# Two tiles at a time into the convolution of a Mamba layer, with W_in stationary

## The chip, the cores and the metric

One core of a Trainium2 chip runs the whole kernel. The metric is the time of one execution in device microseconds; three executions of the kernel before took 3190.46, 3191.35 and 3180.9 us, the median is 3190.46. The engines are TensorE (PE), VectorE (DVE), ScalarE (ACT), GpSimd (POOL) and SyncE (SP); each works through its own list of instructions in order, and semaphores tie the lists together. PEld is PE's loading of weights.

## The reference

A sequence of 4096 tokens of width 512 in float32 goes through two layers, each followed by a residual and a layer norm. The first is a Mamba-2 block, the second a mixture of 4096 single-row experts that are looked up by product keys.

```
zxbcdt = u @ W_in                       # 512 -> z 1024 | xBC 1280 | dt 16
xBC = silu(conv_b + sum_i shift(xBC, 3 - i) * conv_w[i])     # 4 taps over time
x, B, C = split(xBC, [1024, 1152]);  dt = softplus(dt + dt_bias)
y = ssd(x * dt, -exp(A_log) * dt, B, C) + x * D              # scan over time
y = rmsnorm(y * silu(z)) * norm_scale
x1 = layernorm(u + y @ W_out)
h = silu(x1 @ W_up.T + b_up) @ W_down.T + b_down             # 512 -> 2048 -> 256
indices, scores = product_key_topk(h @ W_q.T, keys)          # 8 heads x 8 experts
z = silu((h . down_embed[indices]) * softmax(scores))
out = layernorm(x1 + sum_k z_k * up_embed[indices_k])
```

## The kernel before, in words

The tokens are cut into 32 tiles of 128. Every tile goes through the Mamba layer, the up- and down-projection and the choice of experts, and then through 64 gathered rows per token. POOL issues one indirect DMA for each of the 64 places (L279): 128 rows of 768 numbers, the first 256 for the dot product with h, the last 512 for the weighted sum. The rows land in a ring of 13 buffers; a gather waits until the row that had its buffer 13 places earlier has been used.

The order is written out by hand, one list per engine, in a function `tile(i, first, ahead)` on each. It weaves three things together: the second layer of tile i, the first layer of tile i + 1 (`ahead`), and the gathered rows. The 64 rows stand in 22 groups (`GROUPS`, L59), each letter naming who weighs a row: D is DVE (L1166, into bank 3), P is PE (a diagonal matrix of the coefficients, made by ACT at L666, times the row at L508). Groups 0 to 3 of a tile (`new`) run at the end of its own `tile`, groups 4 to 21 (`old`) in the next one. The dots are all DVE's (L1152), the coefficients ACT's (L657); DVE weighs a row two groups after its dot.

The convolution's input for tile i + 1 is made at the start of `tile(i)`. PE multiplies u's 128 tokens, stationary, with 1280 columns of W_in in three parts (`xbc_proj`, L332 to 344); ACT copies them to `seg` (`xbc_copy`); PE transposes ten blocks (`turn_xbc`, L346 to 356), so that the channels stand on the partitions; ACT (`inputs`, L683 to 693) copies them to `raw` and writes the last tap and the bias to `xc`. DVE adds the other three taps, one instruction of 128 columns for each of the ten channel blocks and each tap (`convolve`, L990 to 999). ACT takes the silu over all (`conv_silu`), and `history` keeps the last three columns for the next tile. On PE and ACT all this stands ahead of, or between, the transpose of x1 (`turn_x1`) and the up-projection (L465). On DVE the taps stand between groups 4 and 13.

At the end of `tile(i)` PE runs, after group 19, `state_in` (L428, the new part of the scan's state), then the transposes of y (L434), which wait for DVE's last product on y (L1036), then the output projection in two halves (L444), with old rows before it and new rows behind. DVE there runs softmax, groups 0 and 1, `new_state` (L1043, waits for `state_in`), group 2, the sum and norm of the previous tile (`back_sum`, `back_norm`), group 3, the residual (L1053) and the first layer's norm, whose last instruction (L1064) writes x1 and lets the next `tile` begin. The add of b_down on DVE (`private`, L1070) writes h.

Before the first tile the time steps of all tiles are made in four blocks (`dt_proj`, `turn_dt`, `copy_dt`, `raw_dt`) from u's blocks, which lie in the ring's memory; the softplus of blocks 1 to 3 (`softplus(1)`) stands on DVE between tile 0's norm and `tile(0)`. SP loads u transposed (`ut`) and u for each tile and stores the result.

Of the kernel before, what the change touches and what calls it, by code (L numbers as in the profile page):

```python
# [20 lines left out]
U32 = mybir.dt.uint32  # L21
# [26 lines left out]
PARTS = 3  # L48
# [26 lines left out]

def rows_of(g, kind):
    return [k for k in range(FIRST[g], FIRST[g + 1]) if KINDS[k] == kind]

def build(nc, uT, u, W_in, W_out, W_upT, W_downT, W_q, keysT, embed, consts, iota8, conv_w, conv_b,  # L80
          dt_bias, A_log, D_cols, norm_cols, b_up, b_down, out):
    with ExitStack() as ctx:
# [3 lines left out]
        def sem(name):  # L86
# [10 lines left out]
        xskip = sb("xskip", [P, KX, P])  # L97
# [13 lines left out]
        ut = sb("ut", [P, D])  # L111
        h = sb("h", [P, DP])
        raw = sb("raw", [P, KC, TAPS - 1 + P])
        h1 = sb("h1", [P, 2, BANK])
        xc = sb("xc", [P, KC, P])
# [12 lines left out]
        v1 = sb("v1", [P, NG, TOP])  # L128
        i1 = sb("i1", [P, NG, TOP], U32)
        v2 = sb("v2", [P, EH, TOP])  # L130
        place = sb("place", [P, 2, EH, TOP], U32)
# [6 lines left out]
        acc = sb("acc", [P, 2, D])  # L138
        zp = sb("zp", [P, PICKS])
        raised = sb("raised", [P, EH, TOP])  # L140
        coef = sb("coef", [P, PICKS])
# [6 lines left out]
        uT_v = ut[:, :].rearrange("p (k c) -> p k c", k=KD)  # L148
        prob_v = prob[:, :, :].rearrange("p n k -> p (n k)")
# [3 lines left out]
        yT = xdec  # L153
        h1T = seg
        u_tok = zs[:, D:DI]
# [5 lines left out]
        total, obuf = acc[:, 0, :], acc[:, 1, :]  # L161
# [3 lines left out]
        Y_BANKS, ST_BANKS, YT_BANKS, OP, XBC_BANKS = (6, 7), (4, 1), (2, 0), 6, (7, 2, 0)  # L165
        X1T, UP_BANKS, DOWN, HT, SIM_BANKS, SUM = 6, (4, 1, 7, 2), 6, 6, (7, 6), 5
        running = bank[3]

        XR_BANKS = (4, 1, 4)
# [5 lines left out]
        u_stage = [stage[:, a:a + DTB * D].rearrange("p (t k c) -> p t k c", t=DTB, k=KD) for a in (WQ_END, 0)]  # L175
# [3 lines left out]
        dt_stage = [acc[:, 1, :], x1[:, :]]  # L179
        soft_buf = {0: [acc[:, 0, n * P:(n + 1) * P] for n in range(3)],  # L180
                    1: [acc[:, 0, 0:3 * P], acc[:, 1, 0:3 * P], diag_c[:, 0:3, :].rearrange("p a b -> p (a b)")]}
# [19 lines left out]
        hist_ok, raw_ok, tap_ok, xc_ok, z_ok, am_ok, e_ok, dec_ok = (  # L201
            sem(n) for n in ("hist_ok", "raw_ok", "tap_ok", "xc_ok", "z_ok", "am_ok", "e_ok", "dec_ok"))
        xr_mm, xr_ok, skip_ok = sem("xr_mm"), sem("xr_ok"), sem("skip_ok")
# [15 lines left out]
        def _(sp):  # L219
            def load_u_block(b):  # L220
                sp.dma_start(u_stage[b % 2], uT[b * DTB:(b + 1) * DTB].rearrange("t p (k c) -> p t k c", k=KD))\
                    .then_inc(ublk_in[b % 2], 16)
# [14 lines left out]
            def load_ut(i):  # L237
                sp.wait_ge(z_mm, 2 * i)
                sp.dma_start(ut[:, :], uT[bass.ds(i, 1)].rearrange("t p c -> p (t c)")).then_inc(ut_in, 16)
# [5 lines left out]
            def store(t):  # L245
                sp.wait_ge(o_ok, t + 1)
                sp.dma_start(out[bass.ds(t, 1)].rearrange("t p c -> p (t c)"), obuf).then_inc(out_done, 16)

            load_ut(1)
            load_u(1)  # L250
            load_ut(2)
            for i in range(2, NT - 1):
                load_u(i)
                load_ut(i + 1)
                store(i - 2)
            load_u(NT - 1)
            store(NT - 3)
            store(NT - 2)
# [4 lines left out]
        def _(pool):  # L263
# [19 lines left out]

            gathers(0, 0, True)
# [6 lines left out]
        def _(pe):  # L291
# [11 lines left out]
            def dt_proj(b):  # L303
# [4 lines left out]
                for half in range(2):  # L308
                    for k in range(KD):
                        m = pe.matmul(bank[dt_banks[half]][0:NH, :].rearrange("p (t c) -> p t c", t=DTB // 2),  # L310
                                      w_in[:, k, DPROJ - NH:DPROJ],
                                      u_stage[b % 2][:, half * DTB // 2:(half + 1) * DTB // 2, k, :],
                                      start=(k == 0), stop=(k == KD - 1))
                    m.then_inc(dt_mm, 1)
# [17 lines left out]
            def xbc_proj(i, first, part):  # L332

                if part == 0:
                    pe.wait_ge(ut_in, 16 * i + 16)
                if part == 2:
                    pe.wait_ge(xr_ok, 3 * i + 1)
                elif not first:
                    pe.wait_ge(st_ok, 2 * i - 1 + part)
                lo, hi = part * BANK, min(part * BANK + BANK, CONV)  # L340
                for k in range(KD):
                    m = pe.matmul(bank[XR_BANKS[part]][:, 0:hi - lo], uT_v[:, k, :], w_in[:, k, DI + lo:DI + hi],  # L342
                                  start=(k == 0), stop=(k == KD - 1))
                m.then_inc(xr_mm, 1)

            def turn_xbc(i, first, part):  # L346

                pe.wait_ge(xr_ok, 3 * i + part + 1)
                if not first:
                    if part == 0:  # L350
                        pe.wait_ge(y_ok, 2 * i)
                    else:
                        pe.wait_ge(yT_ok, 2 * i)
                for c in range(4 * part, min(4 * part + 4, KC)):
                    m = pe.transpose(bank[XBC_BANKS[part]][:, (c % 4) * P:(c % 4 + 1) * P], seg[:, c, :], ident)
                m.then_inc(xbc_mm, 1)

            def z_proj(i, b):
                if b == 0:
                    pe.wait_ge(tap_ok, PARTS * (i + 1))  # L360
                for k in range(KD):
                    m = pe.matmul(bank[Z_BANKS[b]][:, :], uT_v[:, k, :], w_in[:, k, b * BANK:(b + 1) * BANK],  # L362
# [11 lines left out]
            def turn_x(i):  # L374
                pe.wait_ge(xc_ok, i + 1)
                for c in range(KX):
                    if c % 4 == 0:
                        pe.wait_ge(e_ok, 4 * i + 1 + c // 4)
                    m = pe.transpose(bank[XT_BANKS[c // 4]][:, (c % 4) * P:(c % 4 + 1) * P], xc[:, c, :], ident)
# [3 lines left out]
                pe.transpose(bank[MISC][:, 0:P], xc[:, KX, :], ident)  # L383
                pe.matmul(bank[MISC][:, P:2 * P], xc[:, KX, :], xc[:, KX + 1, :], start=True, stop=True)
# [5 lines left out]
            def y_off(i, first):  # L390
# [5 lines left out]
                for b in range(2):  # L396
                    if b == 1:
                        pe.wait_ge(dec_ok, 4 * i + 4)
                    m = pe.matmul(bank[YOFF_BANKS[b]][:, :], xc[:, KX + 1, :], state[:, b * BANK:(b + 1) * BANK],
# [24 lines left out]
            def state_in(i):  # L424
                pe.wait_ge(dec_ok, 4 * i + 4)
                for b in range(2):
# [28 lines left out]
            def up_proj(i, b, first, ahead):  # L455
# [6 lines left out]
                elif ahead:  # L462
                    pe.wait_ge(tap_ok, PARTS * (i + 1) + b - 1)
# [49 lines left out]
            def tile(i, first, ahead):  # L513
# [37 lines left out]
                key_scores(i, 1)  # L551
                if ahead:
# [28 lines left out]
            xbc_proj(0, True, 0)  # L581
            xbc_proj(0, True, 1)
            xbc_proj(0, True, 2)
            turn_xbc(0, True, 0)
            turn_xbc(0, True, 1)
# [782 lines left out]
```

## Time and profile before

| | |
|---|---|
| executions | 3190.46, 3191.35, 3180.9 us |
| profiled execution | span 3168.2 us from its first to its last instruction; its own time is not listed apart from the three above |
| PE | 2818.4 us busy, 89% of the span (weight loads 1501.1) |
| DVE | 2783.2 us, 88% |
| ACT | 2105.8 us, 66% |
| POOL | 2098.0 us, 66%, of which the 2048 gathers 2096.7 |
| gathers' queue | 805.44 MB, 76.5% of 16 DMA engines' span |
| TensorE clock granted | 0.956 on the mean |

Busy PE time is modelled, as matmuls overlap; it is not PE at its peak. Idle time of an engine costs something only where another engine waits for it. A float32 product stands in the trace as two MATMUL instructions.

### The profile page before, as it was taken

What the parts mean: (1) busy time and instruction counts of PE and PEld (TensorE: products, weight loads), DVE (VectorE), ACT (ScalarE), POOL (GpSimd) and SP (SyncE); (2) the same over time, 40 slices, a digit from 0 to 9 for tenths busy, and PEclk for the clock granted to TensorE, in tenths of its full rate; (3) what the DMA queues carried; (4) which work ended last, traced back from release to release, by engine and by line L of the source; (5) the groups of instructions that cost most, each with busy time, mean ns of one, the idle gap of its engine ahead of it and who ended that gap; (6) DMA issues with size and microseconds to landing.
All of it is one profiled execution on the core that took longest, in us unless ns stands there. A gap on an engine that the chain in (4) does not pass through costs nothing.

```text
span 3168.2 us, 39919 instructions
## 1 busy us (share of the span) xinstructions
PE 2818.4 (89%) x9216; PEld 1501.1 (47%) x9216; DVE 2783.2 (88%) x10160; ACT 2105.8 (66%) x6641; POOL 2098.0 (66%) x2056
## 2 busy tenths in 40 slices
PE   7998999999899999999999999899899999998963
PEld 4444455545454545444445444444445454444431
DVE  3488999999989899999999899898999999898987
ACT  4476766767776667776666677666676666677642
POOL 0067666677667677666667767667766666766676
PEclk9999999999999999999999999999999999999986
DMA  8078888888888788888888888888888888888888
GB/s 289 16 265 277 276 270 269 274 283 289 275 270 267 261 282 293 279 281 269 269 275 300 263 277 280 265 268 291 270 278 275 271 275 290 282 279 275 269 296 280
DMA packets 189837, 856.45 MB, mean 270 GB/s; under 512 B 36192, under 2 KB 39392, under 8 KB 189088
## 3 DMA queue, kind: packets, MB, share of 16 engines
q0 software_dynamic: 163840, 805.44, 76.5%
q1 hardware_dynamic: 19104, 34.87, 3.2%
q10 hardware_dynamic: 6656, 13.60, 1.2%
q8 instruction: 73, 1.20, 0.1%
q14 instruction: 164, 1.34, 0.1%
HBM read 845.38 MB, written 8.39 MB: 269 GB/s over the span
## 4 chain that ended last, share of the span: by engine, by line
PE 57%; POOL 11%; DVE 10%; DMA 10%; ACT 6%; issue 6%; SPq 0%; DVEq 0%; ACTq 0%; POOLq 0%
PE bank L465 14%; POOL ring L279 11%; DMA ring<-embed,idx 10%; PE bank L508 8%; PE bank L362 7%; PE bank L481 6%; PE bank L342 5%; DVE bank L1166 4%; PE bank L496 4%; PE bank L444 3%; PE bank L371 3%; ACT xc L691 3%; DVE ring L1152 2%; PE bank L472 2%; ACT raw L688 1%
## 5 line engine op out<-in xcount | busy, mean ns | idle before, releaser
L279 POOL DMA_INDIRECT ring<-embed,idx x2048 | 2096.7, 1024 | 1057.9 <-issue 544.3
L1166 DVE SCALAR_TENSOR_TENSOR bank<-ring,coef,bank 128x512 f32<-128x512 f32 x1312 | 990.8, 755 | 7.4 <-issue 0.2
L1152 DVE SCALAR_TENSOR_TENSOR ring<-ring,hcur 128x256 f32<-128x256 f32 x2048 | 827.1, 423 | 185.7 <-DMA ring<-embed,idx 182.6
L508 PE MATMUL bank<-ring,diag_c 128*128 128x512 f32 x1344 | 668.8, 628 | 119.6 <-ACT diag_c L666 103.9
L657 ACT ACTIVATE coef<-prob,zp 128x1 f32<-128x1 f32 x2048 | 459.1, 293 | 456.1 <-DVE ring L1152 454.9
L465 PE MATMUL bank<-w_up,zs 128*128 128x512 f32 x1024 | 490.4, 630 | 69.2 <-ACT zs L779 65.8
L508 PEld LDWEIGHTS bank<-ring,diag_c 128*128 128x128 f32 x1344 | 246.6, 199 | 385.8 <-issue 224.9
L465 PEld LDWEIGHTS bank<-w_up,zs 128*128 128x128 f32 x1024 | 200.7, 201 | 329.7 <-issue 238.6
L997 DVE SCALAR_TENSOR_TENSOR xc<-raw,taps,xc 128x128 f32<-128x128 f32 x960 | 266.0, 351 | 53.8 <-ACT xc L691 53.8
L342 PE MATMUL bank<-w_in,ut 128*128 128x512 f32 (+1 forms) x768 | 285.1, 524 | 4.4 <-ACT seg L679 4.3
L666 ACT ACTIVATE diag_c<-cst,coef 128x128 f32<-128x128 f32 x672 | 234.8, 394 | 49.4 <-PE bank L508 38.9
L444 PE MATMUL bank<-w_out,xdec 128*128 128x512 f32 x512 | 241.5, 627 | 1.4 <-ACT xdec L761 1.3
L786 ACT ACTIVATE h<-bank 128x512 f32<-128x512 f32 x128 | 76.2, 595 | 234.4 <-PE bank L465 234.4
L481 PE MATMUL bank<-w_down,seg 128*128 128x256 f32 x1024 | 231.6, 379 | 0.0
L362 PE MATMUL bank<-w_in,ut 128*128 128x512 f32 x512 | 226.7, 596 | 4.4 <-ACT xc L691 4.4
L342 PEld LDWEIGHTS bank<-w_in,ut 128*128 128x128 f32 x768 | 144.2, 190 | 152.4 <-issue 125.3
L481 PEld LDWEIGHTS bank<-w_down,seg 128*128 128x128 f32 x1024 | 189.6, 190 | 23.1
L1152 DVE DVE_READ_ACCUMULATOR ring<-ring,hcur 128x1 f32 x2048 | 175.2, 86 | 0.0
L444 PEld LDWEIGHTS bank<-w_out,xdec 128*128 128x128 f32 x512 | 105.6, 208 | 146.3 <-issue 125.8
L362 PEld LDWEIGHTS bank<-w_in,ut 128*128 128x128 f32 x512 | 97.8, 191 | 127.6 <-issue 127.6
L712 ACT ACTIVATE seg<-cst,cur 128x128 f32<-128x128 f32 x512 | 155.6, 390 | 0.0
L792 ACT ACTIVATE seg<-bank,bup 128x128 f32<-128x128 f32 x512 | 145.8, 373 | 14.1 <-PE bank L472 14.1
(147 smaller groups left out, 3685.1 us busy)
## 6 DMA issues: line engine op xcount, KB each, us to landing
ring<-embed,idx POOLq DMA_INDIRECT x2048, 4.6
ring<-uT SPq DMA_DIRECT2D x4, 2048.0 KB, 14.3
ut<-uT SPq DMA_DIRECT2D x32, 256.0 KB, 6.5
zs<-u SPq DMA_DIRECT2D x32, 256.0 KB, 5.7
out<-acc SPq DMA_DIRECT2D x32, 256.0 KB, 4.7
w_up<-W_upT ACTq DMA_DIRECT2D x1, 4096.0 KB, 12.7
w_in<-W_in ACTq DMA_DIRECT2D x1, 2560.0 KB, 17.0
w_in<-W_in ACTq DMA_DIRECT2D x1, 2048.0 KB, 21.5
```

The source lines that it names most:

```text
L279: pool.indirect_dma_start(out=ring[:, k % RING, :], out_offset=None, in_=embed, in_offset=bass.IndirectOffsetOnAxis(ap=idx[:, half, k:k + ...
L342: m = pe.matmul(bank[XR_BANKS[part]][:, 0:hi - lo], uT_v[:, k, :], w_in[:, k, DI + lo:DI + hi], start=(k == 0), stop=(k == KD - 1))
L362: m = pe.matmul(bank[Z_BANKS[b]][:, :], uT_v[:, k, :], w_in[:, k, b * BANK:(b + 1) * BANK], start=(k == 0), stop=(k == KD - 1))
L444: m = pe.matmul(bank[OP][:, :], yT[:, c * P:(c + 1) * P], w_out[:, c, :], start=(c == 0), stop=(c == KX - 1))
L465: m = pe.matmul(bank[UP_BANKS[b]][:, :], x1T[:, k, :], w_up[:, k, b * BANK:(b + 1) * BANK], start=(k == 0), stop=(k == KD - 1))
L481: m = pe.matmul(bank[DOWN][:, 0:DP], h1T[:, c, :], w_down[:, c, :], start=(c == 0), stop=(c == KU - 1))
L508: m = pe.matmul(bank[SUM][:, :], diag_c[:, (len(PE_ROWS) * t + n) % DIAGS, :], ring[:, k % RING, DP:ROW], start=(n == 0), stop=(n == len(P ...
L657: m = act.activation(coef[:, k:k + 1], prob_v[:, k:k + 1], ACT.Silu, scale=zp[:, k:k + 1])
L666: act.activation(diag_c[:, (len(PE_ROWS) * t + n) % DIAGS, :], ident, ACT.Copy, scale=coef[:, k:k + 1]).then_inc(diag_ok, 1)
L997: m = dve.scalar_tensor_tensor(out=xc[:, c, :], in0=raw[:, c, j:j + P], scalar=taps[:, c, j:j + 1], in1=xc[:, c, :], op0=ALU.mult, op1=ALU ...
L1152: m = dve.scalar_tensor_tensor(out=ring[:, k % RING, 0:DP], in0=ring[:, k % RING, 0:DP], scalar=1.0, in1=hcur[:, :], op0=ALU.mult, op1=ALU ...
L1166: dve.scalar_tensor_tensor(out=total if n == len(DVE_ROWS) - 1 else running[:, :], in0=ring[:, k % RING, DP:ROW], scalar=coef[:, k:k + 1], ...
```

## The change

- u transposed is laid out and loaded for a pair of tiles (256 tokens). `x_part(j, part)` makes the convolution's input of pair j in five parts of two channel blocks: W_in's columns are stationary, the 256 tokens move, and the result already has the channels on the partitions. `xbc_proj`, `turn_xbc` and `xbc_copy` go.
- `raw` and `xc` hold 256 tokens; ACT's `inputs`, the silu, and DVE's taps work on 256 columns, once a pair. `history` moves behind the silu.
- Parts 0 and 1 of the next pair run at the end of even tiles ("early"), parts 2 to 4 at the start of odd tiles ("late"); the taps all run in odd tiles.
- In even tiles `state_in` moves behind the first half of the output projection, and waits for ACT's `inputs` of parts 0 and 1, which use the same banks.
- To make room, `v1`, `v2`, `i1` and `place` lie in `xdec`, `yT` in `seg`, `coef` in `zp`, `xskip` in `raw`, and the result is normed and stored in place in `total`; waits are added for that (`idx_ok`, `y_mm`, `out_done`).
- Block 3 of the time steps and `softplus(1)` move into `tile(0)`: PE's part behind the key scores, DVE's behind the experts' numbers, and the first gathers wait for it.

The diff, cut to its core. PE, the functions and then `tile`:

```diff
+            def x_part(j, part):
                 if part == 0:
+                    pe.wait_ge(ut_in, 16 * j + 16)
+                for n in range(2):
+                    c = DI + (2 * part + n) * P
+                    for k in range(KD):
+                        m = pe.matmul(bank[X_BANKS[part]][:, n * W2:(n + 1) * W2], w_in[:, k, c:c + P], uT_v[:, k, :],
+                                      start=(k == 0), stop=(k == KD - 1))
                 m.then_inc(xbc_mm, 1)
...
-            def state_in(i):
+            def state_in(i, early):
                 pe.wait_ge(dec_ok, 4 * i + 4)
+                if early:
+                    pe.wait_ge(tap_ok, PARTS * (i + 1) // 2 + EARLY)
...
-                if ahead:
-                    xbc_proj(i + 1, False, 0)
-                    xbc_proj(i + 1, False, 1)
-                    xbc_proj(i + 1, False, 2)
-                    turn_xbc(i + 1, False, 0)
-                    turn_xbc(i + 1, False, 1)
-                    turn_xbc(i + 1, False, 2)
+                late = ahead and i % 2 == 1
+                early = i % 2 == 0 and i // 2 + 1 < NJ
+                if late:
+                    x_part((i + 1) // 2, 2)
+                    x_part((i + 1) // 2, 3)
                 turn_x1(i)
+                if late:
+                    x_part((i + 1) // 2, 4)
                 old(4, 5, 6)
...
                 key_scores(i, 1)
+                if first:
+                    dt_proj(3)
+                    turn_dt(3)
...
                 old(18, 19)
+                if early:
+                    x_part(i // 2 + 1, 0)
+                elif ahead:
+                    state_in(i + 1, False)
                 if ahead:
-                    state_in(i + 1)
                     turn_y(i + 1)
+                if early:
+                    x_part(i // 2 + 1, 1)
                 old(20, 21)
                 if ahead:
                     out_proj(i + 1, False, 0)
                 new(0)
+                if early:
+                    state_in(i + 1, True)
                 if ahead:
                     out_proj(i + 1, False, 1)
                 new(1, 2, 3)
```

ACT, `inputs` and the end of `tile`; in odd tiles its start has `inputs` of parts 2, 3 and 4 before `old(4)`, `turn_x1` and `old(6)`:

```diff
+            def inputs(j, part):
+                at = bank[X_BANKS[part]]
+                c0 = 2 * part
+                if part == 0 and j > 0:
+                    act.wait_ge(hist_ok, j)
+                    act.wait_ge(y_mm, 2 * j)
+                act.wait_ge(xbc_mm, PARTS * j + part + 1)
+                act.activation(raw[:, c0:c0 + 2, TAPS - 1:], at[:, :].rearrange("p (a c) -> p a c", a=2), ACT.Copy)
+                for n in range(2):
+                    m = act.activation(xc[:, c0 + n, :], at[:, n * W2:(n + 1) * W2], ACT.Identity,
+                                       bias=cbias[:, c0 + n:c0 + n + 1], scale=taps[:, c0 + n, TAPS - 1:TAPS])
                 m.then_inc(tap_ok, 1)
...
                     state_decay(i + 1, range(NH // 2))
+                if early:
+                    inputs(i // 2 + 1, 0)
+                if ahead:
                     state_decay(i + 1, range(NH // 2, NH))
                     turn_y(i + 1)
+                if early:
+                    inputs(i // 2 + 1, 1)
                 new(0, 1)
```

DVE, `convolve` and the first part of the taps' places in `tile`; the 15 steps go on in the same way, two after each group up to 9, one after 10, 11 and `private`:

```diff
-                for c in range(4 * part, min(4 * part + 4, KC)):
-                    m = dve.scalar_tensor_tensor(out=xc[:, c, :], in0=raw[:, c, j:j + P], scalar=taps[:, c, j:j + 1],
+                for c in range(2 * part, 2 * part + 2):
+                    m = dve.scalar_tensor_tensor(out=xc[:, c, :], in0=raw[:, c, j:j + W2], scalar=taps[:, c, j:j + 1],
                                                  in1=xc[:, c, :], op0=ALU.mult, op1=ALU.add)
...
+                old(4)
+                taps_of(0, 1)
+                old(5)
+                taps_of(2, 3)
...
                 numbers(i)
+                if first:
+                    raw_dt(3)
+                    softplus(1)
                 if ahead:
                     scaled_x(i + 1)
```

## Rows read from the trace of the kernel before

**Rows 1.** Waits, whole run: engine, line, waited for: us in total, times, longest
```profile
POOL ring L279 <- PE bank L508: 301.2, 142, 4.4
DVE ring L1152 <- DMA ring<-embed,idx: 182.6, 242, 3.4
PE bank L434 <- DVE xdt L1036: 107.7, 31, 5.5
ACT zs L722 <- PE bank L362: 86.7, 33, 2.8
```
**Rows 2.** Chain of waits, the tile at 1504: start us, us, what
```profile
1502.39 8.59 PE bank L342 x24
...
1516.43 8.83 PE bank L465 x16
...
1536.46 5.20 PE bank L481 x24
...
1541.68 0.44 DVE h L1070
...
1563.92 1.02 POOL ring L279
```
**Rows 3.** Timeline, DVE, end of L1064 and start of L1070, tiles 2, 29, 31
```profile
278.44 0.55 DVE L1064 TENSOR_SCALAR xdt<-xdt,mv,sm 128x512 f32<-128x512 f32 x1
...
316.06 0.42 DVE L1070 TENSOR_TENSOR h<-bank,bdown 128x256 f32<-128x256 f32 x1 [0.57 <-PE bank L481]
...
2823.05 0.55 DVE L1064 TENSOR_SCALAR xdt<-xdt,mv,sm 128x512 f32<-128x512 f32 x1
...
2858.98 0.42 DVE L1070 TENSOR_TENSOR h<-bank,bdown 128x256 f32<-128x256 f32 x1 [0.68 <-PE bank L481]
...
3011.55 0.55 DVE L1064 TENSOR_SCALAR xdt<-xdt,mv,sm 128x512 f32<-128x512 f32 x1
...
3044.17 0.42 DVE L1070 TENSOR_TENSOR h<-bank,bdown 128x256 f32<-128x256 f32 x1
```
**Rows 4.** Windows from x1 to h: window, length, busy us (count) by engine, PE clock, DMA
```profile
1504.25:1541.68 37.43, 35.20 (x120) 20.28 (x118) 32.86 (x109) 22.04 (x75) 27.39 (x28) 0.95 0.87 291
3012.10:3044.18 32.08, 27.79 (x90) 16.10 (x90) 26.13 (x80) 15.30 (x57) 24.43 (x26) 0.90 0.91 318
```
**Rows 5.** Timeline, DVE, weighing, dot, weighing, ten taps
```profile
1520.69 0.75 DVE L1166 SCALAR_TENSOR_TENSOR bank<-ring,coef,bank 128x512 f32<-128x512 f32 x1
1521.35 0.42 DVE L1152 SCALAR_TENSOR_TENSOR ring<-ring,hcur 128x256 f32<-128x256 f32 x1
...
1521.69 0.75 DVE L1166 SCALAR_TENSOR_TENSOR bank<-ring,coef,bank 128x512 f32<-128x512 f32 x1
...
1530.16 2.71 DVE L997 SCALAR_TENSOR_TENSOR xc<-raw,taps,xc 128x128 f32<-128x128 f32 x10
```
**Rows 6.** Timeline, PE, up-projection's first half in tile 31
```profile
3018.89 7.03 PE L465 MATMUL bank<-w_up,zs 128*128 128x512 f32 x16
```
**Rows 7.** Timeline, PE and DVE, end of the tile at 1504
```profile
1583.52 1.09 PE L434 MATMUL bank<-cst,xdt 128*128 128x128 f32 x8 [3.03 <-DVE xdt L1036]
1584.45 1.02 PE L508 MATMUL bank<-ring,diag_c 128*128 128x512 f32 x2
1585.67 7.13 PE L444 MATMUL bank<-w_out,xdec 128*128 128x512 f32 x16 [0.19 <-ACT xdec L761]
...
1589.40 1.28 DVE L1043 TENSOR_TENSOR state<-state,bank 128x512 f32<-128x512 f32 x2
...
1596.42 0.75 DVE L1053 SCALAR_TENSOR_TENSOR xdt<-bank,sm,zs 128x512 f32<-128x512 f32 x1
```
**Rows 8.** Timeline, PE and DVE, start: z and up-projection of tile 0, block 3's softplus
```profile
48.96 8.80 PE L362 MATMUL bank<-w_in,ut 128*128 128x512 f32 x16 [4.38 <-ACT xc L691]
...
117.58 8.62 PE L465 MATMUL bank<-w_up,zs 128*128 128x512 f32 x16 [3.41 <-issue]
...
103.89 0.29 DVE L942 TENSOR_TENSOR steps<-bank,small 128x128 f32<-128x128 f32 x1 [5.45 <-PE bank L322]
...
116.78 0.36 DVE L972 TENSOR_SCALAR steps<-acc 128x384 f32<-128x384 f32 x1
```

More of the change, by code:

```diff
@@ L47 @@
 KX = DI // P
-PARTS = 3
+PARTS = 5
+NJ = NT // 2
+W2 = 2 * P
+EARLY = 2
 KU = DC // P
@@ L73, in signal_of @@
     return PE_GRPS.index(max(g for g in PE_GRPS if FIRST[g] <= k)) + 1
+TAP_ORDER = [(p, j) for of in ((0, 1), (2, 3, 4)) for j in range(TAPS - 1) for p in of]
+TAP_AT = {pj: n for n, pj in enumerate(TAP_ORDER)}
+NTAP = len(TAP_ORDER)
 def rows_of(g, kind):
@@ L137, in build @@
         hcur = sb("hcur", [P, DP])
-        acc = sb("acc", [P, 2, D])
+        total = sb("total", [P, D])
         zp = sb("zp", [P, PICKS])
         raised = sb("raised", [P, EH, TOP])
-        coef = sb("coef", [P, PICKS])
+        coef = zp
         diag_c = sb("diag_c", [P, DIAGS, P])
@@ L152, in build @@
         y = xdt
-        yT = xdec
         h1T = seg
+        yT = seg[:, 0:KX, :].rearrange("p a b -> p (a b)")
         u_tok = zs[:, D:DI]
@@ L246, in store @@
                 sp.wait_ge(o_ok, t + 1)
[L247 to L258, printed above, removed]
+                sp.dma_start(out[bass.ds(t, 1)].rearrange("t p c -> p (t c)"), total[:, :]).then_inc(out_done, 16)
+            for i in range(NT):
+                if i % 2 == 0 and i // 2 + 1 < NJ:
+                    load_ut(i // 2 + 1)
+                if i + 1 < NT:
+                    load_u(i + 1)
+                if i > 0:
+                    store(i - 1)
             store(NT - 1)
@@ L579, in tile @@
                 new(1, 2, 3)
[L581 to L585, printed above, removed]
-            turn_xbc(0, True, 2)
+            for part in range(PARTS):
+                x_part(0, part)
             pe.wait_ge(wz_in, 16)
@@ L597, in _ @@
             turn_dt(1)
-            state_in(0)
+            state_in(0, False)
             dt_proj(2)
@@ L830, in new @@
                         coefs(i, g)
-                if ahead:
-                    history(i + 1)
+                late = ahead and i % 2 == 1
+                early = i % 2 == 0 and i // 2 + 1 < NJ
+                if late:
+                    inputs((i + 1) // 2, 2)
                 old(4)
-                if ahead:
-                    xbc_copy(i + 1, 0)
-                    xbc_copy(i + 1, 1)
-                    xbc_copy(i + 1, 2)
-                    inputs(i + 1, 0)
+                if late:
+                    inputs((i + 1) // 2, 3)
+                turn_x1(i)
                 old(5)
-                if ahead:
-                    inputs(i + 1, 1)
-                turn_x1(i)
+                if late:
+                    inputs((i + 1) // 2, 4)
                 old(6)
-                if ahead:
-                    inputs(i + 1, 2)
                 save_x1(i, first)
@@ L866, in tile @@
                 old(13)
+                if first:
+                    soft_parts(1)
+                if late:
+                    conv_silu((i + 1) // 2)
                 if ahead:
-                    conv_silu(i + 1)
                     masked_steps(i + 1, range(3 * NH // 4, NH), False)
@@ L898, in tile @@
                 new(3)
-            for b in range(3):
-                xbc_copy(0, b)
-            for b in range(3):
-                inputs(0, b)
+            for part in range(PARTS):
+                inputs(0, part)
             masked_steps(0, range(NH), True)
@@ L1287, in _ @@
             time_steps(0)
-            for j in range(TAPS - 1):
-                for part in range(PARTS):
-                    convolve(0, j, part)
+            for part, j in TAP_ORDER:
+                convolve(0, j, part)
             dve.wait_ge(w_out_in, 16)
```

180 lines of the change are left out of this document (72 added, 108 removed).

## The prediction

> **What bounds the kernel now.** I read the engine shares first: PE and DVE are both near 88%, POOL at 66%, so no share names a bound. The waits say more [rows 1]: POOL's gathers wait 301 us for PE's row sums, DVE waits 183 us for gathered rows, PE 108 us for y. The reader is to see three engines waiting for each other, none of them the bound all the time. So next the chain of waits over one tile [rows 2]. From x1 (the first layer norm, end of L1064) it runs on PE: x-projection 8.59 us, up-projection from 1516.43, down-projection to DVE's add of b_down (L1070, "h" below), then scores, z and prefix sums, also PE. From 1563.92 it is gathers and their landings, and the tile's end, from y onward, is DVE work without a gap. A tile lasts (3011.55 - 278.44)/29 = 94.2 us from x1 to x1. From x1 to h it takes 37.1 us in the first tile I count (316.06 less 278.99) and 35.4 in the last (2858.98 less 2823.60); the mean of the 28 tiles between is 36.6 [rows 3].
>
> The last tile, 31, is a test that the trace already holds. Nothing is ahead of it, so its stretch from x1 to h has no x-projection, no convolution input and no tap. It takes 3044.17 - 3012.10 = 32.1 us [rows 3], and h waits there for no PE: DVE has been waiting for gathers. POOL issues 26 gathers in 32.08 us, 1.23 us each, against 28 in 37.43, 1.34 each, in the tile at 1504 [rows 4].
>
> **The change, part by part.** *PE.* Per pair of tiles it drops 20 transposes and the round trip over ACT's copies; 40 products of 256 columns replace 16 of 512 and 8 of 256. Each is two instructions, 80 in all. The down-projection has the same shape: 24 in 5.20 us, 0.217 each, weight loads hidden [rows 2]. So a pair pays 17.3 us; five parts of 3.46 us, two in the even tile's end and three at the odd tile's start.
>
> *Even tile, x1 to h.* No part and no tap lies there, as in tile 31. I take 32.1 plus 0.2 for the time steps, which tile 31 lacks: 32.3, or 4.3 us less. The other end: only what POOL waits for PE in the stretch goes, about 1.6 us less, while the gathers keep their 1.34 us; tile 31 is the nearer row.
>
> *Odd tile, x1 to h.* DVE carries all taps of the pair. Its own work up to h is 28 dots of 0.34 us and 23 weighings of 0.66 [rows 5], 24.7 us, and 0.2 for the time steps. 14 of the 15 tap steps come before h, two instructions each. One on 128 columns costs 0.27 us (10 in 2.71); 256 columns does not occur. Its bounds are 0.27 and the 0.66 of the 512-column weighing; I take the straight line between, 0.40, which lies by the 0.34 of the 256-column dot. 28 x 0.40 = 11.2, so h at 36.1 against 36.6; I count 0.4 us less, leaving a little for waits. At the bounds, h would come at 34.4 (then the gathers hold it) or 43.4. PE is no rival here: three parts, old rows and the up-projection from 9.7 us after x1 give the down-projection's end near 33.5. ACT's copies for the pair (5 + 10 instead of 6 + 6 + 20 instructions) lie beside this; if they held up x1's transpose, the 2.6 us from PE's 33.5 to DVE's 36.1 cover it. The convolution's silu on ACT, now 2560 columns in odd tiles, costs a good 1 us more there; the gates behind it wait 86.7/33 = 2.6 us for z [rows 1], and that hides it.
>
> *From h to the end of the tile* PE's order is unchanged: h, scores, z, sums, then gathers. I carry the two gains through unshortened.
>
> *Even tile, end.* Two parts go in on PE. Part 0 takes the slot where PE waits 3.03 us for y [rows 7] and is free: the waits view gives 107.7 us of that in 31 tiles [rows 1]. Part 1 is not free, because state_in, which had run before y, now stands behind it. From y's transposes at 1583.52: 0.93 us for them, 3.46 for part 1, 0.86 for one old row, 3.44 for half the output projection (7.13 for both), 0.86 for the first half of state_in: 1593.1. DVE's new_state (L1043) began at 1589.40 [rows 7]; its second half gets its input at 1594.0 and ends at 1594.6 instead of 1590.7, 3.9 us late. Behind it on DVE stand two gathered groups, the back sum, the residual and x1, an unbroken run that only 0.2 us of gather wait shortens: +3.7 us on x1. state_in also waits for ACT's inputs of both parts; behind it on PE stand half the output projection and the new rows. Part 1 ends at 1587.9, its three ACT instructions take some 1.6 us, PE is at state_in at 1592.2: no wait. The output projection ends at 1597.4, before the residual (1596.42 now) wants it at 1600.1. The new rows follow 3.5 us later than now; POOL's next gather waits for them, but x1 moves by 3.7, so nothing is added. The ends are 0, if those 3.7 us only replace waits for gathers, and 3.7 plus a stretch at half clock (below).
>
> *Buffers and queues.* v1, i1 and the others in xdec, coef in zp, yT in seg: each new wait (idx_ok before end_decay, y_mm before yT, out_done before the last weighing) is for work done some us earlier in the same tile order. SP's loads of ut come half as often with twice the bytes, a tile before their use; store and total have a whole tile. I cost all of it at nothing, and up to a landing of a few us in a tile if a store were late.
>
> *Start.* Pair 0 needs 17.3 us of PE before z instead of the 8.86 us, transposes and copies that end at 48.96 [rows 8]; z moves by about 4.6, back by 1.8 since PE no longer pauses before it (8.80 us at half clock there, against 7.03); 0.7 for the wider silu and taps, and x1 of tile 0 comes 3.5 us later. Tile 0's up-projection, at 117.58 now behind block 3 and the x-projection, starts 1.8 us after x1, some 12 us earlier in all. But the softplus (DVE 103.89 to 117.14, 13.3 us [rows 8]) now stands between tile 0's numbers and tile 1's scaled x, on the path. -12.3 + 13.3 + 3.4 (the stall at tile 0's end) = +4.4.
>
> **The sum.** Even tiles 2 to 28: 14 x (-4.3 + 3.7) = -8.4. Odd tiles 1 to 29: 15 x (-0.4) = -6.0. Tile 30, early gain without its price: -4.3. Start: +4.4. Total -14.3 on the span of 3168.2, 3153.9. The execution's own time is not listed beside that span; the median of 3190.5 lies 22.3 above it and the lowest run 12.7. I keep 22.3: **3176 us**.
>
> The page on TensorE's clock speaks against this change. What the rows show first: with clock 1.00 sixteen instructions of the up-projection take 7.03 us (tile 31), and 8.83 in the tile at 1516, whose stretch ran at a mean clock of 0.95: 1.8 us for one fall [rows 2, 4, 6]. The Trainium skill, TensorE: Matmul & The Clock Gate (HAM oscillation), says that an engine left idle between bursts goes back to half clock and the next burst starts cold. By it each pause that the change opens costs such a stretch: at the even tile's start, where PE now has nothing from the last new rows to x1 (there tile 31 disagrees: it pauses and its up-projection runs at 7.03), and at the 2 us that remain before y. Only the second is on the path; it is the second rival.
>
> **Rivals.** (1) *The stall at new_state is mostly hidden*: DVE waits 183/31 = 5.9 us a tile for gathers, and while it stalls POOL runs ahead. If half is got back, 14 x 1.9 = 26 us less: 3150. Against it: between new_state and the next h in the odd tile DVE's work alone fills the time, so there are hardly waits to replace. (2) *Slower: state_in comes later still.* It stands behind part 1 and half the output projection, all on the path. With one stretch at half clock the even tile's stall is 5.5 instead of 3.7, 14 x 1.8 = 25 us more: 3201; with two, 3226. It decides from about 4.7 us of stall, where all gains are eaten. For it: PE still pauses before y there. Against: part 0 fills most of the 3.03 us. (3) *The odd tile's gathers slip*: 11.9 us of taps instead of 8.1 in one stretch. The pace with taps is 0.10 us a gather worse than without [rows 4], 2.9 us over 28; 3.8/8.1 of that again is 1.3, and h comes at 37.9: 15 x 1.7 = 25 more, 3201. The Trainium skill, SBUF: State Buffer (who interferes with whom), would have it so: a DVE instruction with two SBUF inputs shuts out a GpSimd instruction that reads SBUF.
>
> **How the numbers follow.** Forecast 0.48 (3165 to 3190: two thirds of it clearly faster), rival 1 0.15, rival 2 0.22, rival 3 0.15. A measurement of this kernel tells about 0.3%, 9.6 us, from no change: faster below 3181, slower above 3200. Faster 0.33 + 0.15 = 0.48; same 0.15 + 0.07 + 0.08 = 0.30; slower 0.22. The range 3143 to 3215 leaves out the far ends of rivals 1 and 2 and the tap cost's upper bound, which would give 3270.
>
> **What would show it.** Right: in even tiles x1 to h near 32.3 and L1043 held by PE's state_in some 4 us; in odd tiles h held by DVE, not PE; taps at 0.40 us; POOL near 1.25 us a gather in even stretches. Wrong: even tiles still at 36 us to h; L1043 with no wait; an odd tile above 38; tile times that do not alternate at all.

## The result and the profile after

The changed kernel takes 3215.76 us (median; 3201.09 to 3220.85), the one before 3190.9 beside it (3180.9 to 3195.54): a ratio of 1.0081, with a 95% interval of 1.0058 to 1.0104. It is slower by 0.8%, where 3176 had been the forecast, with 3165 to 3190 as its likeliest range. A second session gave 1.0061 (1.0038 to 1.0083).

The profiled execution after has a span of 3214.4 us and takes 3216.27: about 1.8 us lie around a span, so the profiled execution of before (span 3168.2, some 3170 us in all) was quicker than any of the six timed beside it. The two spans differ by 46 us where the medians differ by 25, so the table below shows the losses larger than they are on the mean. The repeated profiles below gave 3182.7 and 3192.8.

Means over the tiles 2 to 29, from the starts and ends in the two timelines, in us after x1 (the end of the first layer norm); "scores" is how long the 8 instructions of key_scores took:

```
                        before          after
                      even    odd     even    odd
x1 to x1             94.43  94.02    96.55  95.02
down-projection ends 36.76  36.35    31.20  33.53
h begins             36.83  36.38    33.46  36.06
scores                3.60   3.60     4.51   4.72
y_off ends           61.37  60.93    59.33  62.28
y complete           78.64  78.14    76.67  79.73
new_state ends       85.61  85.15    88.24  86.66
```

h comes 3.4 us earlier in the even tile and 0.3 in the odd one, as the change was to bring about. By the end of y_off 2.0 us are left of the 3.4, and the odd tile is 1.35 late. The even tile's end then loses 4.6 us at new_state.

The first loss is seen in PE's lines. Three rows: scores before, then scores and the transposes of h after (line, engine, operation, tiles, count | busy, mean ns | idle time before it and what ended it):

```profile
L496 PE MATMUL bank<-w_key,zs 128*128 128x512 f32 x256 | 116.9, 600 | 0.5 <-ACT zs L798 0.5
```
```profile
L490 PE MATMUL bank<-w_key,zs 128*128 128x512 f32 x256 | 143.8, 714 | 0.5 <-ACT zs L788 0.5
L483 PE MATMUL bank<-cst,h 128*128 128x128 f32 x64 | 15.1, 319 | 86.6 <-DVE h L1063 86.6
```

The same products last 714 ns each instead of 600, and in front of them PE now idles 86.6 us in all for h (18.9 before, by the waits). One even tile, PE's timeline, the kernel after:

```profile
1660.70 0.44 PE L483 MATMUL bank<-cst,h 128*128 128x128 f32 x2 [2.36 <-DVE h L1063]
1660.98 1.02 PE L502 MATMUL bank<-ring,diag_c 128*128 128x512 f32 x2
1661.84 5.29 PE L490 MATMUL bank<-w_key,zs 128*128 128x512 f32 x8
```

and the windows around it (window, length, busy time by engine, granted clock, DMA):

```profile
1659.20:1661.90 2.70, 1.20 (x5) 0.72 (x6) 2.47 (x9) 1.79 (x7) 2.09 (x3) 1.00 0.94 319
1661.90:1668.20 6.30, 6.30 (x12) 2.62 (x11) 5.37 (x25) 6.16 (x22) 4.78 (x6) 0.73 0.87 303
```

PE pauses 2.36 us, runs 1.1 us of other products, and then the granted clock is 0.73 on the mean of a stretch in which PE is busy all the time: part of it at 1.2 instead of 2.4 GHz. The eight listed products take 5.29 us instead of 3.60. In the trace before none of the 28 tiles' scores is longer than 3.60 us; after, they are longer in 11 of 14 even and all 14 odd tiles.

The second loss is the one foreseen. PE, then DVE, in an even tile's end [rows 7 show the same lines before]:

```profile
1703.98 1.09 PE L428 MATMUL bank<-cst,xdt 128*128 128x128 f32 x8 [2.25 <-DVE xdt L1029]
1704.91 3.62 PE L344 MATMUL bank<-ut,w_in 128*128 128x256 f32 x16
1708.37 1.02 PE L502 MATMUL bank<-ring,diag_c 128*128 128x512 f32 x2
1709.23 3.60 PE L438 MATMUL bank<-w_out,seg 128*128 128x512 f32 x8
1712.66 1.88 PE L422 MATMUL bank<-xdec,bcb 128*128 128x512 f32 x4
...
1713.79 1.48 DVE L1036 TENSOR_TENSOR state<-state,bank 128x512 f32<-128x512 f32 x2 [4.23 <-PE bank L422]
```

Part 1 and half the output projection stand ahead of state_in (L422), and DVE waits 4.23 us for it. Over the run, in us, times and the longest:

```profile
DVE state L1036 <- PE bank L422: 70.5, 15, 6.8
```

### The profile page after: what moved, and what is told of

Its sections match the earlier page's. It is cut to its first block, busy times and chain, and to the rows that moved or that the text cites. A ratio compares the mean times of both kernels' runs of the same rounds, so it can differ in the third digit from the quotient of the medians.

```text
span 3214.4 us, 39365 instructions
## 1 busy us (share of the span) xinstructions
PE 2808.2 (87%) x9408; PEld 1571.1 (49%) x9408; DVE 2741.9 (85%) x9680; ACT 2026.0 (63%) x6339; POOL 2094.4 (65%) x2056
## 4 chain that ended last, share of the span: by engine, by line
PE 35%; DVE 27%; POOL 17%; DMA 11%; issue 9%; ACT 1%; POOLq 0%; DVEq 0%; SPq 0%; ACTq 0%
POOL ring L283 17%; DVE bank L1159 11%; DMA ring<-embed,idx 10%; PE bank L502 8%; PE bank L353 6%; DVE ring L1145 6%; DVE xc L990 5%; PE bank L438 4%; PE bank L490 4%; PE bank L362 3%; PE bank L344 3%; PE bank L428 1%; PE bank L371 1%; DVE xdt L1016 1%; PE bank L422 1%
## 5 line engine op out<-in xcount | busy, mean ns | idle before, releaser
L1159 DVE SCALAR_TENSOR_TENSOR bank<-ring,zp,bank 128x512 f32<-128x512 f32 x1312 | 982.0, 748 | 7.3
L655 ACT ACTIVATE zp<-prob,zp 128x1 f32<-128x1 f32 x2048 | 454.5, 287 | 708.6 <-DVE ring L1145 703.4
L502 PE MATMUL bank<-ring,diag_c 128*128 128x512 f32 x1344 | 699.4, 652 | 157.9 <-ACT diag_c L664 144.5
L502 PEld LDWEIGHTS bank<-ring,diag_c 128*128 128x128 f32 x1344 | 253.3, 202 | 439.4 <-issue 228.0
L344 PE MATMUL bank<-ut,w_in 128*128 128x256 f32 x1280 | 290.0, 383 | 0.0
L664 ACT ACTIVATE diag_c<-cst,zp 128x128 f32<-128x128 f32 x672 | 234.8, 394 | 48.9 <-PE bank L502 38.4
L344 PEld LDWEIGHTS bank<-ut,w_in 128*128 128x128 f32 x1280 | 243.5, 192 | 44.8 <-issue 13.9
L438 PE MATMUL bank<-w_out,seg 128*128 128x512 f32 x512 | 237.2, 612 | 1.5 <-ACT seg L751 1.5
L990 DVE SCALAR_TENSOR_TENSOR xc<-raw,taps,xc 128x256 f32<-128x256 f32 x480 | 201.0, 472 | 5.7 <-ACT xc L676 5.7
L475 PEld LDWEIGHTS bank<-w_down,seg 128*128 128x128 f32 x1024 | 189.6, 190 | 23.1
L438 PEld LDWEIGHTS bank<-w_out,seg 128*128 128x128 f32 x512 | 101.4, 200 | 135.4 <-issue 123.0
L353 PEld LDWEIGHTS bank<-w_in,ut 128*128 128x128 f32 x512 | 97.1, 190 | 123.6 <-issue 123.6
L490 PE MATMUL bank<-w_key,zs 128*128 128x512 f32 x256 | 143.8, 714 | 0.5 <-ACT zs L788 0.5
```

The lines of the kernel that those rows point to most:

```text
L344: m = pe.matmul(bank[X_BANKS[part]][:, n * W2:(n + 1) * W2], w_in[:, k, c:c + P], uT_v[:, k, :], start=(k == 0), stop=(k == KD - 1))
L353: m = pe.matmul(bank[Z_BANKS[b]][:, :], uT_v[:, k, at], w_in[:, k, b * BANK:(b + 1) * BANK], start=(k == 0), stop=(k == KD - 1))
L438: m = pe.matmul(bank[OP][:, :], yT[:, c * P:(c + 1) * P], w_out[:, c, :], start=(c == 0), stop=(c == KX - 1))
L475: m = pe.matmul(bank[DOWN][:, 0:DP], h1T[:, c, :], w_down[:, c, :], start=(c == 0), stop=(c == KU - 1))
L490: m = pe.matmul(bank[SIM_BANKS[b]][:, :], hT[:, c, :], w_key[:, c, b * BANK:(b + 1) * BANK], start=(c == 0), stop=(c == KP - 1))
L502: m = pe.matmul(bank[SUM][:, :], diag_c[:, (len(PE_ROWS) * t + n) % DIAGS, :], ring[:, k % RING, DP:ROW], start=(n == 0), stop=(n == len(P ...
```

## The experiments

**The pause before h filled.** Two products go behind the last down-projection, into a bank that is free there.

```
                 down_proj(i, 3, first, ahead)
+                for k in range(2):
+                    pe.matmul(bank[4][:, :], ident, w_up[:, k, 0:BANK], start=True, stop=True)
                 turn_h(i, ahead)
```

> Two extra 512-column products go to PE right after the last down-projection, in its pause before h (their result is used by nothing); nothing else differs from the changed kernel. Clock theory: the granted clock falls there because PE now pauses 2.3 to 2.5 us before h; with the pause filled, the scores last 3.6 us again instead of 4.52 and 4.72, h to y_off 22.7 instead of 24.0 and 24.3, the even tile 95.2 instead of 96.55, the odd 93.4 instead of 95.02: 15 x 1.3 + 15 x 1.7 = 45 us less than the changed kernel's 3216, near 3171, 0.6% under the kernel before. Rival, the excess is not the clock but the order of gathers and DVE work behind h: within 5 us of 3216. Rival, the fall only moves to the next stretch: scores 3.6 us, z or the prefix sums longer by as much, 3200 to 3216.

Measured: 3161.61 us, 0.9917 of the kernel before (0.9893 to 0.9941), some 52 us less than the changed kernel (0.9917 against 1.0081). 45 us had been expected. Scores are long in 1 tile of 28, even tiles last 94.97, odd 92.65. One even tile, PE's timeline and then a window of it:

```profile
1629.97 1.88 PE L543 MATMUL bank<-w_up,cst 128*128 128x512 f32 x4
1632.35 0.44 PE L483 MATMUL bank<-cst,h 128*128 128x128 f32 x2 [0.49 <-DVE h L1065]
1632.62 1.02 PE L502 MATMUL bank<-ring,diag_c 128*128 128x512 f32 x2
1633.48 3.60 PE L490 MATMUL bank<-w_key,zs 128*128 128x512 f32 x8
```
```profile
1633.00:1639.00 6.00, 6.00 (x15) 2.66 (x14) 5.52 (x26) 5.97 (x23) 4.48 (x6) 1.00 0.88 298
```

h itself comes no earlier (33.37 and 36.11 us after x1). Nothing but work without use was added, and the kernel is 1.6% quicker: the clock theory holds. The fall does not reappear later: from the scores' end to the end of y_off it takes 19.3 us as in the kernel before.

**State_in early.** It goes right behind y's transposes; part 1 moves behind the new rows, ACT's copies of it to the odd tile's start.

```
                 if early:
-                    x_part(i // 2 + 1, 1)
+                    state_in(i + 1, True)
                 old(20, 21)
...
                 new(0)
-                if early:
-                    state_in(i + 1, True)
                 if ahead:
                     out_proj(i + 1, False, 1)
                 new(1, 2, 3)
+                if early:
+                    pe.wait_ge(st_ok, 2 * i + 4)
+                    x_part(i // 2 + 1, 1)
```

> state_in runs right behind y's transposes, as in the kernel before; part 1 goes behind the new rows of the even tile (waiting for new_state) and ACT's copies of part 1 to the start of the odd tile. Stall theory: scan's gate to new_state takes 7 us again instead of 11.6, the even tile 92.4 instead of 96.55; the odd tile 95.0 to 96.0, since PE gets 3.5 us more at its start of which its 2.5 us pause before h takes most: 14 x 4.1 less 0 to 15 x 1, near 3160 (3155 to 3175). Rival, x1 is held by gathers anyway and the stall only replaced that wait: even tile 95.5 to 96.5, 3200 to 3216. Clock theory besides: the odd tile's scores fall towards 3.6 us, since PE no longer pauses before h there; the even tile's stay at 4.5.

Measured: 3175.33, ratio 0.9967 (0.9949 to 0.9985). The wait at new_state is gone (1.1 us in all, for ACT), the even tile lasts 91.11, the odd one 96.13. The median stands at the upper end of its range and the tile times look like the forecast, but the expectation on the clock failed: scores are long in only 5 tiles of 28 (3.79 and 3.75 us on the mean), although PE still pauses 2.08 us before h, in the odd tile too. So part of the gain is the clock's, and the length of the pause alone does not decide whether the clock falls. The trace is of the quickest of twelve executions (3157.74 us), so other executions of this kernel may have had more falls.

**Both edits**, the products in even tiles alone.

> Both: state_in right behind y's transposes with part 1 behind the new rows, and the two extra products before h in even tiles alone (their result is used by nothing). If the two causes are separate, the gains add up: even tile 96.55 - 4.1 - 1.3 = 91.1, odd tile 93.5 to 95.0, total 3130 to 3155, 1 to 2% under the kernel before. If x1 is held by gathers once both are gone, the sum falls short: 3160 to 3180.

Measured: 3152.78, ratio 0.9907 (0.9876 to 0.9938). Even tiles 90.15, odd 96.79 where 93.5 to 95.0 had been expected: a pair takes 186.94 against 187.62 with the filled pause alone. What the even tile gains by state_in's place, 4.8 us, the odd tile gives back to 0.7. Of that 4.1, 3.8 are lost before h (39.9 us after x1 instead of 36.1). DVE waits for gathers there, 2.8 us a tile over the 14 odd tiles, and another 0.5 for ACT's copies; with the filled pause alone both together make 0.1. Why the gathers are late is seen in one odd tile (x1 at 1689.8) on PE, POOL and DVE; the second fence has POOL at the same place with the filled pause alone (x1 at 1692.5):

```profile
1702.26 1.88 PE L502 MATMUL bank<-ring,diag_c 128*128 128x512 f32 x4
...
1705.17 1.23 POOL L283 DMA_INDIRECT ring<-embed,idx  x1 [5.17 <-issue]
...
1711.64 0.42 DVE L1147 SCALAR_TENSOR_TENSOR ring<-ring,hcur 128x256 f32<-128x256 f32 x1 [1.80 <-DMA ring<-embed,idx]
```
```profile
1703.30 1.10 POOL L283 DMA_INDIRECT ring<-embed,idx  x1 [1.83 <-issue]
```

Part 1, which the edit took out of the even tile's end, now stands on PE ahead of the old rows of group 4 (L502). On the mean of the odd tiles they end 14.6 us after x1 instead of 9.8, and POOL pauses 5.1 us instead of 1.7. The profile names no releaser for these pauses; but in both runs the next gather goes out 0.9 us after those rows end, as a gather that waits for their buffers would. A rival reading is that the stall at new_state had let the gathers run ahead, and that this lead is now missing. 5 us before x1 the issued gathers are indeed 5.1 rows ahead of the dots instead of 7.0. But at x1 it is 4.4 against 5.0, and 10 us later 5.3 against 5.0, so there is no lead to miss when POOL pauses. The odd tile pays for PE's load at its start. No run takes the stall away and leaves the odd tile's start as it was, so what the stall costs by itself is not shown.

**The time-step block back.** Block 3's products, copies and softplus go back to where they stood before the change, ahead of tile 0.

```
             out_proj(0, True, 1)
+            dt_proj(3)
+            turn_dt(3)
             tile(0, True, True)
...
                 numbers(i)
-                if first:
-                    raw_dt(3)
-                    softplus(1)
...
             norm1(0)
+            raw_dt(3)
+            softplus(1)
```

> The time-step block 3 is put back to where it was before the change (its products behind tile 0's output projection, its softplus behind tile 0's x1); the rest is the changed kernel. Theory: the start's 5 us beyond the predicted 4.4 come from the pause of PE before tile 0's masked products, which the moved softplus opens: x1 of tile 1 at 187 to 190 instead of 193.2, and PE's masked products for tile 1 at 4.1 us instead of 7.7; the total 3 to 6 us less, 3210 to 3213. Rival, the softplus costs the same wherever it stands: x1 of tile 1 within 1 us of 193. In either case the tiles from 2 on keep 96.5 and 95.0.

Measured: 3202.84, ratio 1.0034 (1.0007 to 1.006); x1 of tile 1 at 187.1 instead of 193.2, the tiles after it unchanged (96.79, 94.75). The move costs 6.1 us. The reason given for it failed, though: the masked products were to fall to 4.1 us and did not. Their first rows in tile 0, in the changed kernel and then in this run:

```profile
163.58 0.43 PE L407 MATMUL bank<-cst,raw 128*128 128x128 f32 x1 [5.28 <-DVE seg L1007]
163.80 0.95 PE L410 MATMUL bank<-xdt,seg 128*128 128x64 f32 x4
```
```profile
157.55 0.45 PE L407 MATMUL bank<-cst,raw 128*128 128x128 f32 x1 [2.25 <-DVE seg L1004]
157.79 0.96 PE L410 MATMUL bank<-xdt,seg 128*128 128x64 f32 x4
```

Four of these products take 0.95 us in both, the whole group 7.7 us, where a later tile's takes 4.2: both start at the lower clock, behind a pause of 5.28 and of 2.25 us. The 6.1 us are lost before these products. With the block moved, h of tile 0 comes 7.2 us earlier (129.1 instead of 136.3), and the softplus then stands for 13.3 us between tile 0's numbers and tile 1's scaled x.

**The same products in the kernel before**, as a control.

> The kernel before with the same two extra 512-column products behind its last down-projection (their result is used by nothing). Control for the run that filled PE's pause before h. There PE pauses only 18.9/32 = 0.6 us before h and the scores run at full clock already. Clock theory: the products give back nothing at that place, they last 1.72 us of which the pause covers 0.6, and turn_h comes 1.1 us later in each of 32 tiles: some 36 us slower than before, 1.1%; scores stay at 3.6 us. Rival, that extra products help wherever they stand because they raise the granted clock of what follows: no slower than before.

Measured: 3213.5, ratio 1.0088 (1.0056 to 1.0121); its lines have:

```profile
L496 PE MATMUL bank<-w_key,zs 128*128 128x512 f32 x256 | 115.2, 592 | 0.5 <-ACT zs L800 0.5
L489 PE MATMUL bank<-cst,h 128*128 128x128 f32 x64 | 12.3, 273 | 0.0
```

Scores were at full clock already and stay so; from the start of h to the scores it takes 2.55 us instead of 1.62, and that is paid in every tile. The products are worth something only in a pause.

**Part 4 behind the scores**, on top of both edits, to relieve PE at the odd tile's start; and the same with block 3 back.

```
-                if late:
-                    x_part((i + 1) // 2, 4)
                 old(4, 5, 6)
...
                 key_scores(i, 1)
+                if late:
+                    x_part((i + 1) // 2, 4)
```

> On top of the run with both edits: in odd tiles part 4 of the pair goes from before the up-projection to behind the scores, into bank 1 instead of bank 0, with its taps behind DVE's top_half and its copies behind ACT's masked steps. In that run PE had work without a pause from y to the end of the down-projection, which came 37.8 us after x1 and held h (39.9). If PE's load there is what the odd tile lost: down-projection at 34.4, h near 35, scores done near 39 instead of 45.6, and after part 4's 3.5 us z begins near 42.5 instead of 45.4: 15 x 2.9 = 43 us less than that run, near 3110. Rival, DVE (taps behind the scores) or ACT (its copies before the silu and z's gates) holds the tile's scaled x then and gives it back: 3140 to 3160.

> The same with time-step block 3 back in its old place. Adds what that gave by itself in the profiled executions: x1 of tile 1 some 6 us earlier than in the run without it, the rest unchanged: 6 us less than that run.

Measured: 3158.74, ratio 0.9911 (0.9886 to 0.9935), and 3152.51, 0.9893 (0.987 to 0.9916), 6.2 us less for the block as expected. The down-projection ends at 34.6 and h comes at 36.5, 3.3 us earlier. That bears out the reading of the run before: group 4's rows now end 11.1 us after x1, and POOL pauses 1.6 us; 1.7 us of DVE's taps left the stretch as well. But the scores end at 42.2, not near 39, and with part 4 between, z begins at 45.5 as without the edit (45.4). The total is the rival's, and the rival's waits are there. Two waits of the first run, us in total, times and the longest; the upper one was 13.8 us without the edit, the lower not among the waits:

```profile
DVE xc L996 <- ACT xc L683: 59.6, 27, 3.8
ACT xc L689 <- DVE xc L996: 41.7, 15, 2.8
```

The taps wait for ACT's copies and the silu for the taps; DVE's numbers, and with them the scaled x, come 2.3 us later (67.3 after x1).

**Block 3 back with both edits, and with the filled pause alone.**

> The run with both edits (state_in right behind y's transposes, products before h in even tiles) and block 3 of the time steps in its old place. Undoing the block's move gave x1 of tile 1 6 to 12 us earlier in the two kernels tried; if that adds up here too, 3141 to 3147, 1.2% under the kernel before. Rival, the start's gain is given back by a later pause of PE: 3150 to 3156.

> The changed kernel with only two things altered: the extra products before h in all tiles, and block 3 in its old place. By the sums: 3161.6 less 6 to 12, 3150 to 3156. It parts the two ways to the gain: if this is as quick as the kernel with state_in moved, the stall at new_state cost nothing that PE's load at the odd tile's start did not take back.

Measured: 3152.97, ratio 0.9857 (0.9833 to 0.9881), and 3150.29, ratio 0.9864 (0.9847 to 0.9881). The first came out in its rival's range, the second in the one expected; against the kernel before on the same chip both are 1.4% quicker and don't differ. In the pair without the block, the run with both edits had been 8.8 us under the one with the filled pause alone, with overlapping intervals. So moving state_in, with part 1 in the odd tile as its price, gains little or nothing once the pause is filled. The comparison is not clean: with both edits the products stand in even tiles alone, and in the first of these two runs the scores are long in 5 of 14 odd tiles, in the second in none. State_in moved with products in all tiles was not run. The simplest version that beats both kernels is therefore the change, two products in PE's pause, and the block where it was.

**Both kernels again.**

> The changed kernel again, for a second trace and more executions. In the first trace the clock fell behind PE's pause before h in 11 of 14 even tiles and in 14 of 14 odd ones; in the run with state_in moved, the same pause of over 2 us was followed by a fall in far fewer tiles. If the fall follows from the pause alone, the second trace shows scores of 4.5 to 4.7 us again and 3205 to 3220. If something that differs from execution to execution decides which of the pauses is followed by a fall, scores lie anywhere between 3.6 and 4.7, and the span follows the mean clock: 3165 to 3220, lower where the clock is higher.

> The kernel before again, for a second trace. Its first profiled execution was quicker than its timed runs. By the same two theories: scores stay at 3.6 us here in either case, since PE's pause before h is 0.6 us; the falls before y and behind x1 differ in number, with the span: 3170 to 3195.

Measured: after 3204.33 (3194.64 to 3211.82), its second trace with a span of 3192.8 and long scores in 9 of 14 even and 10 of 14 odd tiles, against 11 and 14 in the first. Before again: a span of 3182.7, scores of 3.60 us in all 28. So the same program meets a different number of falls from one execution to the next. The span moves with the mean clock: in nine of the ten executions with block 3 back the spans run from 3165.5 us, at a mean clock of 0.955, to 3208.8, at 0.948, with a correlation of -0.91; it is -0.85 in the six with the filled pause (spans within 11.4 us, clock 0.960 to 0.964) and -0.65 in the twelve with state_in moved.

## Why the prediction was wrong, step by step

The forecast was 3176 and the median 3216, 40 us more. By the traces the sum was made for a span of 3153.9 and 3214.4 was measured, 60.5 us more; the other 20 were covered by luck, by the 22.3 us carried over (last point below). Tile by tile, after less before: even tiles 2 to 28, 14 x 2.12 = +29.7 where -8.4 was predicted; odd tiles 1 to 29, +12.8 (tile 1 -1.2, the others 14 x 1.00) where -6.0; tile 30, -6.3 where -4.3; start +9.4 where +4.4; the end +0.8. The differences are 38.1 + 18.8 - 2.0 + 5.0 + 0.8 = 60.7.

- **The step that failed** is "From h to the end of the tile PE's order is unchanged ... I carry the two gains through unshortened." The order is unchanged, PE's clock is not. From h to the end of y_off an even tile loses 1.3 us and an odd one 1.7: 14 x 1.3 + 15 x 1.7 = 44 of the 60.5 (33 by the second traces, with 1.1 and 1.2). Filling the pause took it back, and the control excludes that the products help wherever they stand. The prediction had even worked out this pause for the odd tile, "2.6 us from PE's 33.5 to DVE's 36.1", and counted it as cover. The rule that speaks for it is the one quoted there, from the Trainium skill, TensorE: Matmul & The Clock Gate (HAM oscillation): an engine left idle between bursts falls back to half clock, and the next burst starts cold. With 4.51 and 4.72 us for 3.60 the trace agrees, in 25 of 28 tiles; with state_in moved a pause of 2.08 us was followed by a fall in 5 of 28. The prediction had looked for the price only at the even tile's start, where h waits for gathers anyway, and before y.
- *Even tile, x1 to h*: 32.3 predicted, 33.5 measured. DVE waits for gathers there as in tile 31 [rows 4], 6.6 us a tile, so the bound was named right; the gain is 3.4 instead of 4.3, which makes 13 us of the miss.
- *Odd tile*: h at 36.1 was predicted and came at 36.06, held by DVE. The taps cost 201.0/480 = 0.42 us each, for 0.40:

```profile
L990 DVE SCALAR_TENSOR_TENSOR xc<-raw,taps,xc 128x256 f32<-128x256 f32 x480 | 201.0, 472 | 5.7 <-ACT xc L676 5.7
```

  The third rival (gathers slip, h at 37.9) did not occur.
- *Even tile, end*: a stall of 3.7 us was predicted, 4.1 net measured (y complete to x1: 15.8 before, 19.9 after), for the reason given. The first rival, that it is got back since gathers run ahead, is not seen: in the odd tile behind it DVE has no wait for gathers left before h, and its own work sets the time, as the prediction argued. What taking the stall away would gain stays open: with the pause filled the even tile gained 4.8 us by it and the odd tile lost 4.1, but to the part of PE's work that was moved there.
- *The second rival* (3201 to 3226) holds the time, and its stretch at half clock is real, but it put that between y and state_in; the stall came out near its size at full clock. That its number fits is luck.
- *Start*: x1 of tile 0 at 102.0 was predicted as 3.5 us late and is 3.6 late. Then -12.3 + 13.3 = +1.0 was predicted up to tile 1's scaled x, and 0.7 was measured (159.55 for 158.84). 3.5 more are the masked products at the lower clock, which the sum did not have, and the end of tile 0 costs 5.0 where 3.4 was predicted. The -12.3 also hid that moving the block is a loss: 5.5 us of it come without the move (h of tile 0 at 136.3 with the block back, 141.8 before), so the move itself gives 7.2 for 13.3.
- *The 22.3 us* between the profiled execution of before and its median were carried over as if they lay around the span. 1.8 us lie there; the rest is the scatter from one execution to the next, which moves with the mean clock.

Without the new falls the change is worth about what was forecast, though not by its parts. With the pause filled a pair lasts 187.6 us against 188.5 to 189.6 in the two traces of before, and -1.0 was forecast; against the first trace the even tile has +0.5 for -0.6 and the odd one -1.4 for -0.4. Two things stay open: why equal pauses are followed by a fall in 25 and 19 of 28 tiles in the two traces of the changed kernel and in 5 with state_in moved, and what of the scatter is left once no pause of PE is open to it. The runs show only that the filled pause is hardly ever followed by one: in 1 tile of 28, in none of 28 with block 3 back, and in 1 of the 14 filled ones with both edits.

## What to carry to other kernels

Work taken from an engine that is not the bound is not free when that engine is TensorE: look where its new pause will lie, and whether the products right behind it are on the path, for they may run at half clock. Where they are, put something into the pause, useful or not, and only there. When you take a stall away by moving the work in front of it, look at what stands behind the place that it goes to: here the gathers of the next tile waited for rows that part 1 now delayed.

## What the runs showed of the hardware that was not expected

- One tap instruction over 256 columns costs 0.42 us in the trace after, where 128 columns cost 0.27 [rows 5]: doubling the columns adds 0.15.
